# Two MoE layers: fewer gathers at the end of a layer, another order of loads, and layer 0's last block added to x on the chip

## The edit

At the end of a layer no gather, transpose, seed or low part is made for blocks that don't exist: the loops end one step (GpSimd two) earlier, and those steps are written out behind them with `ahead=False`. GpSimd waits for the gate table ahead of the first scatter, no longer ahead of the gather of block 2. SyncE loads the fourth expert before the stores of the normalised rows, seed 0 alone before seeds 1 and 2, and the fifth expert ahead of layer 1's attention weights. The reload of x goes in four transfers. The last block of layer 0 isn't scattered: its gated rows are left in `xg`, TensorE multiplies them by a one-hot matrix for each tile of x, and VectorE adds the result to the reloaded x. The last block of layer 1 is scattered straight from `xg`. The filler matmuls between the layers go from 50 to 18, behind the one-hot products, and fillers of 4 come ahead of the last second product and of the one-hot products. The end of the kernel waits for the last scatter on SyncE.

```diff
@@ -41,7 +41,7 @@
 
-BUSY_LOAD, BUSY_TOP, BUSY_LIST, BUSY_GATHER, BUSY_LAYER = 32, 28, 16, 12, 50
+BUSY_LOAD, BUSY_TOP, BUSY_LIST, BUSY_GATHER, BUSY_LAYER, BUSY_LAST = 32, 28, 16, 12, 18, 4
 XT_BANKS = (0, 1, 2, 3, 4, 6)
@@ -72,6 +72,7 @@
         self.x_in2 = sem(f"x_in2_{L}")
+        self.x_in3 = sem(f"x_in3_{L}")
         self.conv_in = sem(f"conv_in_{L}")
@@ -253,6 +254,8 @@
         silu_g = expert_io[:, 2 * C:2 * C + FFN[1].chunk * 2]
+        last_rows = [region_b[:, 512 + 128 * i + (1024 if i >= 4 else 0):][:, 0:P] for i in range(TILES)]
+        last_rel = sb("last_rel", [P, TILES])
         gcol = sb("gcol", [P, 1], I32)
@@ -288,6 +291,9 @@
         scores_dma = sem("scores_dma")
+        rows_mm = sem("rows_mm")
+        rows_added = sem("rows_added")
+        last_hot = sem("last_hot")
         stat = sem("stat")
@@ -342,7 +348,7 @@
 
-        def block_loop(eng, step, tab=None, gates=None):
+        def block_loop(eng, step, lead, tab=None, gates=None):
 
@@ -351,8 +357,10 @@
                 eng.wait_ge(tab, 3)
-            steps(eng, 2, 0, blocks, step)
-            step(blocks, last=True)
+            steps(eng, 2, lead, blocks, step)
+            for n in range(lead, 0, -1):
+                step(blocks - n, ahead=False)
+            step(blocks, ahead=False, last=True)
 
@@ -392,8 +400,9 @@
                 v = src.rearrange("(i p) c -> p i c", p=P)
-                for g, done in enumerate((lay[L].x_in0, lay[L].x_in1, lay[L].x_in2)):
-                    sp.dma_start(xres[:, 4 * g:4 * g + 4, :], v[:, 4 * g:4 * g + 4, :]).then_inc(done, 16)
+                s = lay[L]
+                for done, a, b in ((s.x_in0, 0, 2), (s.x_in1, 2, 4), (s.x_in2, 4, 8), (s.x_in3, 8, 12)):
+                    sp.dma_start(xres[:, a:b, :], v[:, a:b, :]).then_inc(done, 16)
 
@@ -467,27 +476,29 @@
                         load_expert(L, e, 0)
+                load_expert(L, SLOTS, 0)
                 dst = (mid_dram, out_rows)[L].rearrange("(i p) c -> p i c", p=P)
...
                     sp.dma_start(dst[:, 4 * g:4 * g + 4, :], xres[:, 4 * g:4 * g + 4, :]).then_inc(s.store, 16)
-                load_expert(L, SLOTS, 0)
                 sp.wait_ge(s.store, 6 * 16)
-                for e in range(SLOTS):
+                load_seed(L, 0)
+                seed_loaded()
+                for e in range(1, SLOTS):
                     load_seed(L, e)
-                for e in range(SLOTS):
+                for e in range(1, SLOTS):
                     seed_loaded()
                 expert_loaded(L, 0)
+                sp.wait_ge(s.gathered, 16)
+                load_expert(L, SLOTS + 1, 1)
+                expert_loaded(L, 1)
                 if L == 0:
...
                     load_route(1)
-                sp.wait_ge(s.gathered, 16)
-                load_expert(L, SLOTS + 1, 1)
-                expert_loaded(L, 1)
                 for e in range(SLOTS + 2, E):
@@ -500,7 +511,9 @@
                     load_x(1, mid_dram)
-            sp.wait_ge(lay[1].moe_done, 1)
+            sp.wait_ge(lay[1].tab, 2)
+            sp.wait_ge(lay[1].added, 16 * block_count(sp))
+            sp.sem_inc(lay[1].moe_done, 1)
 
@@ -587,6 +600,8 @@
                         pool.wait_ge(s.added, 16 * b)
+                    else:
+                        pool.wait_ge(s.tab, 3)
                     pool.tensor_copy(scol[:, :], col(scatter_tab, b)).then_inc(s.scol, 1)
@@ -604,19 +619,31 @@
                     pool.wait_ge(s.hot_blk, v + 2)
-                pool.wait_ge(s.tab, 3)
-
-                def step(b, last=False):
-                    if not last:
+
+                def last_scatter(b):
+                    pool.wait_ge(s.gathered, 16 * b)
+                    pool.tensor_copy(gcol[:, :], col(scatter_tab, b)).then_inc(s.scol, 1)
+                    pool.wait_ge(s.scol, b + 1)
+                    pool.wait_ge(s.e_sb, b + 1)
+                    pool.wait_ge(s.added, 16 * b)
+                    pool.sem_inc(rows_go, 1)
+                    pool.indirect_dma_start(out=acc, out_offset=bass.IndirectOffsetOnAxis(ap=gcol[:, :], axis=0),
+                                            in_=xg, in_offset=None, bounds_check=TOKENS - 1,
+                                            oob_is_err=False, compute_op=ALU.add).then_inc(s.added, 16)
+
+                def step(b, ahead=True, last=False):
+                    if ahead:
                         gather(b + 2)
-                    if after(b, 1):
+                    if last and L == 0:
+                        pool.wait_ge(s.added, 16 * (b - 1))
+                        pool.wait_ge(s.gated, b)
+                        pool.sem_inc(s.moe_done, 1)
+                    elif last:
+                        last_scatter(b - 1)
+                    elif after(b, 1):
                         scatter(b - 1)
-                    if last:
-                        pool.wait_ge(s.added, 16 * b)
-                        pool.wait_ge(s.gathered, 16 * b + 16)
-                        pool.sem_inc(s.moe_done, 1)
-
-                block_loop(pool, step)
+
+                block_loop(pool, step, 2)
 
@@ -787,7 +814,7 @@
                     for j in range(2):
-                        if L == 0 and j == 1:
+                        if L == 0 and j == 1 and ahead:
                             e_next = expert_of(b + 1)
@@ -801,6 +828,8 @@
                                                  ACT.Silu).then_inc(s.silu, 1)
+                    if not ahead:
+                        return
                     if L == 1:
@@ -811,7 +840,7 @@
                 xT_high(0)
-                block_loop(act, step, s.tab)
+                block_loop(act, step, 1, s.tab)
 
@@ -856,10 +885,22 @@
                     dve.wait_ge(lay[0].moe_done, 1)
+                def x_here(j):
+
+                    dve.wait_ge((s.x_in0, s.x_in1, s.x_in2, s.x_in2, s.x_in3, s.x_in3)[j], 16)
+                    if L == 1:
+                        tiles = slice(2 * j, 2 * j + 2)
+                        dve.wait_ge(rows_mm, j + 1)
+                        nc.vector.tensor_tensor(xres[:, tiles, :], xres[:, tiles, :],
+                                                bank[XT_BANKS[j]][:, :].rearrange("p (i c) -> p i c", i=2), ALU.add
+                                                ).then_inc(rows_added, 1)
+                        dve.wait_ge(rows_added, j + 1)
+                    sums_of(range(2 * j, 2 * j + 2))
+
                 for g in range(4):
                     if g < 3:
-                        dve.wait_ge((s.x_in0, s.x_in1, s.x_in2)[g], 16)
-                        sums_of(range(4 * g, 4 * g + 4))
+                        x_here(2 * g)
+                        x_here(2 * g + 1)
                         stats_of(range(4 * g, 4 * g + 4), LN_EPS[0])
@@ -1132,13 +1173,26 @@
 
-                def tables(b, last):
-                    pieces = None if last else piece_range(dve, b)
+                def last_onehot(b):
+
+                    nc.vector.scalar_tensor_tensor(out=last_rel[:, :], in0=tile_first[:, :], scalar=-1.0,
+                                                   in1=col(id_sb[:, 0, :], b).to_broadcast([P, TILES]),
+                                                   op0=ALU.mult, op1=ALU.add).then_inc(last_hot, 1)
+                    dve.wait_ge(last_hot, 1)
+                    for a, tiles in ((512, slice(0, 4)), (2048, slice(4, TILES))):
+                        n = tiles.stop - tiles.start
+                        nc.vector.tensor_tensor(region_b[:, a:a + n * P].rearrange("p (i t) -> p i t", i=n),
+                                                iota[:, :].unsqueeze(1).to_broadcast([P, n, P]),
+                                                last_rel[:, tiles].unsqueeze(2).to_broadcast([P, n, P]),
+                                                ALU.is_equal).then_inc(last_hot, 1)
+
+                def tables(b, ahead):
+                    pieces = piece_range(dve, b) if ahead else None
                     if after(b, 1) and not f.bias_row:
...
 
-                def step(b, last=False):
+                def step(b, ahead=True, last=False):
                     if after(b, 1):
@@ -1149,7 +1203,7 @@
                     if L == 0:
-                        pieces = tables(b, last)
+                        pieces = tables(b, ahead)
                     if L == 1 and not last:
@@ -1157,25 +1211,28 @@
                                                     ).then_inc(s.h, 1)
-                    if not last:
+                    if ahead:
                         xT_low(b + 1)
                     if L == 1:
-                        pieces = tables(b, last)
+                        pieces = tables(b, ahead)
+                    if last and L == 0:
+                        last_onehot(b - 1)
                     if after(b, 1):
...
                             dve.wait_ge(s.y_moved, b - 2)
+                        rows = xg if last else y_sb(b - 1)
                         if f.bias_row:
```

(22 more changed lines are left out.)

## The computation

```python
x = x + _L0_conv_ref(_ln_c(x), L0_conv_W_qkv, L0_conv_W_proj, L0_conv_b_proj)
t = _to_tokens(x)
t = t + _L0_ffn_ref(_ln_t(t), L0_ffn_gate_w, L0_ffn_gate_b, L0_ffn_w1, L0_ffn_b1, L0_ffn_w2, L0_ffn_b2)
x = _from_tokens(t, x)
x = x + _L1_conv_ref(_ln_c(x), L1_conv_W_qkv, L1_conv_W_proj, L1_conv_b_proj)
t = _to_tokens(x)
t = t + _L1_ffn_ref(_ln_t(t), L1_ffn_router_w, L1_ffn_W1, L1_ffn_b1, L1_ffn_W2, L1_ffn_b2)

# layer 0's experts; layer 1's have h = x @ W1 + b1 (two halves a, g) and act = a * silu(g)
for i in range(e):
    h = jax.nn.silu(xf @ w1[i] + b1[i])
    y = h @ w2[i] + b2[i]
    out = out + y * comb[:, i:i + 1]
```

## The kernel as it stood

| What | Value |
|---|---|
| time, median of 3 runs (lowest, highest) | 612.24 us (607.44, 615.18) |
| the profiled execution: its own time, its span | 610.04 us, 607.7 us |
| busy: PE, DVE, ACT, POOL | 547.5, 333.5, 335.6, 288.3 us |
| chain of waits: PE, DMA, DVE, issue | 66%, 12%, 7%, 5% of the span |
| one block of layer 0 on PE (h transposes at 108.18 and 114.91) | 6.73 us |
| loads of the seed rows on the chain, layer 0 and layer 1 | 9.21 us, 10.63 us |
| block 2's gather on the chain, layer 0 and layer 1 | 4.31 us, 2.79 us |
| last second product of layer 0, start and end | 289.78 to 295.06 us |
| first statistics of layer 1 begin | 305.19 us |
| one DVE addition onto two tiles of x in layer 0's attention (L969) | 0.59 us |
| granted clock of PE in 290 to 295 us and in 592 to 597 us | 0.50, 0.52 |
| last scatter issued by POOL | 599.38 us |

### Profiler output for the unedited kernel

The page is one execution under the profiler, slowest core; times in us unless marked ns, Lnnn a source line. Parts: engine busy times, 40 slices in busy tenths (PEclk is TensorE's granted clock), DMA queues, the critical chain, the costliest instruction groups (busy, mean ns, idle before and its releaser), DMA issues.

```text
span 607.7 us, 15574 instructions
## 1 busy us (share of the span) xinstructions
PE 547.5 (90%) x3570; PEld 480.5 (79%) x3571; DVE 333.5 (55%) x729; ACT 335.6 (55%) x608; POOL 288.3 (47%) x346
## 2 busy tenths in 40 slices
PE   8999767999999999997959997699999999999962
PEld 4887326999999899996638873389999999999962
DVE  6558873456534555562185578644566564655420
ACT  5785514566655667664166754245666566665530
POOL 4648041455654466564354350434556555554432
PEclk9999989999999999999769999799999999999985
DMA  8533686356532553325162207822364464222110
GB/s 287 148 97 73 208 299 213 76 139 153 124 57 40 143 128 58 88 35 161 32 217 66 76 5 259 310 82 42 90 165 133 120 177 118 43 72 44 31 26 9
DMA packets 48568, 70.54 MB, mean 116 GB/s; under 512 B 9048, under 2 KB 39968, under 8 KB 48544
## 3 DMA queue, kind: packets, MB, share of 16 engines
q1 hardware_dynamic: 34272, 55.87, 28.7%
q0 software_dynamic: 10944, 14.17, 13.5%
q10 hardware_dynamic: 3328, 0.20, 0.3%
HBM read 57.54 MB, written 13.73 MB: 117 GB/s over the span
## 4 chain that ended last, share of the span: by engine, by line
PE 66%; DMA 12%; DVE 7%; issue 5%; ACT 3%; POOL 3%; SPq 1%; POOLq 1%; DVEq 0%; ACTq 0%
PE banks L1185 16%; PE banks L1187 15%; PE banks L1186 15%; PE banks L1393 6%; PE banks L1224 5%; DMA seed_rows<-in_L_ffn_b_dram 3%; DMA expert_io<-xn_dram,gcol 3%; DVE stats L831 2%; PE banks L1362 2%; PE banks L1298 2%; DMA mid_dram<-expert_io,scol 1%; DMA xres<-in_x_dram 1%; PE banks L1235 1%; DVE xres L969 1%; DMA out_dram<-expert_io,scol 1%
## 5 line engine op out<-in xcount | busy, mean ns | idle before, releaser
L1185 PE MATMUL banks<-w_hi,hT_hi 128*128 (+2 forms) x392 | 119.2, 304 | 6.1 <-DVE hT_lo L1147 6.1
L1185 PE MATMUL banks<-w_hi,xT_hi 128*128 x336 | 119.6, 356 | 5.4 <-DVE xT_lo L1088 3.4
L1187 PE MATMUL banks<-w_hi,xT_lo 128*128 x336 | 115.0, 342 | 0.0
L1186 PE MATMUL banks<-w_lo,xT_hi 128*128 x336 | 114.5, 341 | 0.0
L1187 PE MATMUL banks<-w_hi,hT_lo 128*128 (+2 forms) x392 | 114.1, 291 | 0.0
L1186 PE MATMUL banks<-w_lo,hT_hi 128*128 (+2 forms) x392 | 114.0, 291 | 0.0
L760 ACT COPY banks<-seed_rows 128x1024 f32 (+1 forms) x58 | 66.8, 1151 | 35.4 <-SPq L421 31.0
L1185 PEld LDWEIGHTS banks<-w_hi,hT_hi 128*128 128x128 f32 (+2 forms) x392 | 78.0, 199 | 8.0 <-issue 6.5
L563 POOL TENSOR_TENSOR w_lo<-raw,w_hi 128x1024 fp32r<-128x1024 f32 (+1 forms) x24 | 60.4, 2539 | 47.8 <-ACT w_hi L639 47.8
L1186 PEld LDWEIGHTS banks<-w_lo,hT_hi 128*128 128x128 f32 (+2 forms) x392 | 78.5, 200 | 0.0
L583 POOL DMA_INDIRECT expert_io<-xn_dram,gcol x56 | 56.8, 1015 | 45.7 <-POOL gcol L579 43.6
(11 more groups left out here) (196 smaller groups left out, 915.7 us busy)
## 6 DMA issues: line engine op xcount, KB each, us to landing
raw<-in_L_ffn_w_dram SPq DMA_DIRECT2D x32, 512.0 KB, 3.9
raw<-in_L_ffn_W_dram SPq DMA_DIRECT2D x16, 672.0 KB, 4.0
raw<-in_L_ffn_W_dram SPq DMA_DIRECT2D x16, 336.0 KB, 3.8
seed_rows<-in_L_ffn_b_dram SPq DMA_DIRECT2D x8, 672.0 KB
seed_rows<-in_L_ffn_b_dram SPq DMA_DIRECT2D x8, 512.0 KB
xn_dram<-raw SPq DMA_DIRECT2D x6, 512.0 KB, 3.0
xres<-in_x_dram SPq DMA_DIRECT2D x3, 512.0 KB, 4.5
wqkv<-in_L_conv_W_qkv_dram SPq DMA_DIRECT2D x2, 768.0 KB, 5.6
```

The source lines that it names most:

```text
L1185: pe.matmul(out, hi, w_high, start=first, stop=False, skip_group_check=onto)
L1186: pe.matmul(out, hi, w_low, start=False, stop=False, skip_group_check=onto)
L1187: return pe.matmul(out, lo, w_high, start=False, stop=last, skip_group_check=onto)
```

## On the chip

Change in run time: -2.8%.

The kernel with the change takes 594.26 us (median of 4, 592.25 to 595.42), the kernel before 611.54 us in the same runs (607.44 to 615.18). The ratio is 0.9716, with a 95% interval of 0.9646 to 0.9786. The profiled execution's span went from 607.7 to 590.5 us.

The account below looks back on a forecast made before the run. TensorE was taken to bound the expert stages at 6.73 us a block; starts 5, seam 6.5 and end 4 summed to 15.5 us off 612.24, middle 597 us, likeliest 596, range 587 to 605 us.

Parts of the forecast that it names:

- The two starts: Starts of both layers' expert stages: dropping GpSimd's hold and loading seed 0 alone were to gain 5 us in sum.
- the hold of GpSimd: Layer 0's start: block 2's gather was held by the gate table; dropping that was to give about 2.5 us.
- the same hold: Layer 1's start: dropping the gate-table wait, where the same gather took 2.79 us, was to give about 1.5 us.
- The order of the loads: Both starts: loading seed 0 alone was to give 0.5 us a layer, as first rows and seeds arrive together.
- The seam: Between the layers: about 6 us from gather, scatter and reload less one-hot additions, 1 more with filler; summed as 6.5 us.
- The useless gather: At the seam: a gather of 5.58 us goes, of which TensorE waits some 1.5 us.
- Fillers that hold the clock: At the seam: 1 us more gained if the filler holds the clock.
- The end: End of the kernel: without transpose, register loads, gather and copy, 4 us were to be gained.
- The stall of 2.01 us: At the end: TensorE stood 2.01 us at the loop's exit before a transpose nobody needs.
- The feared exit stalls of the unrolled steps: Opposing case: extra unrolled steps each cost a stall like 2.01 us on three engines, eating seam and end; 613 us.

## Afterwards

### Why the prediction was right, and where it was not

The kernel was forecast at 596 us and takes 594.3: the end was right, and the terms of the sum partly not. The main cause of the gain is that TensorE stands far less at the two starts of the expert stages (7.3 of the 17.2 us of the span, 5.6 of them in layer 0, where it had stood 3.54 us for the rows of block 2) and at the two ends of their loops, where waits of 2.0 to 3.3 us are now under 0.5 us, and that its clock no longer falls in those waits. Two parts, each put back alone, take back about half of the gain: GpSimd's wait for the gate table ahead of that gather (602.5 us, 8.2 more) and the order of the loads (603.8 us, 9.5 more). Both act on the same arrival of rows, and they don't add: in the traces the first lengthens layer 0's start by 5.1 to 6.4 us and the second by 1.7 to 3.0, more together than the 5.6 that the change gained there. The second takes 4.1 us more in layer 1's start. What is left of the two amounts lies for the most part in stages that neither was meant to touch, 2.0 us in layer 1's attention and 3.0 ahead of the first gather, and isn't explained.

- **The two starts, forecast 5 us.** Stage by stage they gained 5.6 us in layer 0 and 1.7 in layer 1. In layer 0 the hold of GpSimd was rightly found, but priced at 2.5 us, too low. The whole wait of 3.54 us went, and behind it the second product had run on at 0.72 granted clock over 6 us, between the two levels of 1.2 and 2.4 GHz, which cost about 1.5 us more (4.65 us from block 2's transpose to the next h transposes, against 3.09 us after the change). The Trainium skill, "TensorE: Matmul & The Clock Gate", section "HAM oscillation — how this bites in real kernels", describes such a kernel, where each wait for DMA leaves the work behind it to start on the low clock; the trace agrees, with 0.72 after the wait and 1.00 without it. In layer 1 the same hold was priced at 1.5 us and was worth nothing: TensorE had stood only 0.16 us for those rows, and with the hold put back alone the start took 18.4 us, where kernels without it took 18.0 to 18.5. The 2.79 us that the gather had on the chain of waits were not a wait of TensorE's. What layer 1's start gained came with the order of the loads.
- **The order of the loads, forecast 0.5 us a layer.** This was the step that failed most. It looked only at whether seeds or rows come first, and took the arrival of the rows as fixed. With the old order put back alone the rows of layer 1's first gather arrived after 4.9 us in place of 3.0, with 2 MB of the fourth expert and then 2 MB of seeds issued from 12 us before that gather; its start took 22.1 us in place of 18.0, layer 0's 19.7 in place of 16.7, and the kernel 603.8 us. The kernel before, with the same order, had 19.8 us in layer 1, so what the order costs there varies from one trace to the next. The Trainium skill, "DMA: Bandwidth & Descriptors", section "Issuing engines are not separate DMA queues", says that DMAs run on the same 16 engines and interleave, whichever engine issues them; by the slower arrival of GpSimd's gather behind SyncE's loads, the trace agrees.
- **The seam, forecast 6.5 us.** From layer 0's first block to layer 1's gather 5.6 us were gained, but not by the mechanism named. The forecast took the last scatter (3.14 us) and the reload of x (4.05 us) off the path in exchange for six additions of the last block's rows, formed by one-hot products on the chip. Without these, the last block scattered as ever, the kernel took 594.9 us: the addition is worth nothing that can be told from zero. The reload can't begin before the scatter of block 26 has landed, 3.9 us after the last product, so it isn't hidden under that product; only its own first rows come sooner, and 4.1 us of additions take that back. What did shorten the seam is VectorE's loop ending one step earlier. Its exit (2.46 us, ahead of the last block's `hT_lo`, the low part that TensorE's last product needs) stood between the transposes of the last block's h and that product; now it falls where TensorE has a first product to run. The wait there went from 3.30 to 0.35 us and the product from 5.30 us at half clock to 2.97. With the ends alone changed in the kernel before, the stretch from the last h transposes to layer 1's gather took 97.3 us, against 97.1 with everything and 101.1 before. The useless gather, forecast at 1.5 us, was no gain by itself: with the ends alone changed TensorE stood 1.46 us at nearly the same place all the same, and layer 0's loop took 177.5 us, before 177.4. That wait is 0.49 us after the whole change, and 1.51 us with the register loads of the next point but one put back.
- **Fillers that hold the clock, forecast up to 1 us.** Without them the kernel took 594.4 us and the clock stayed at 1.00. They do nothing.
- **The end, forecast 4 us.** 2.5 us were gained in layer 1's loop and 2.6 behind it. The stall of 2.01 us was read as that of a useless transpose with register loads. Taking out the transpose and the other useless work left it at 2.03 us. Moving back behind the loop only the two loads that fetch the last experts' numbers from a table into TensorE's registers brought it back (2.03 us in place of 0.45, and 599.1 us for the kernel), so they are its cause. Of the kernel's 4.8 us the trace places 2.0 in that loop. Leaving out the copy ahead of the last scatter was rightly counted as a gain, of about 0.9 us: that scatter goes out 0.95 us after the one before it has landed, and 1.81 us after where the copy is still made.

That the errors nearly cancelled is why the sum came out close, and that was luck: the two starts together and the end were forecast too small, the hold in layer 1, the one-hot addition and the fillers too large. The feared exit stalls of the unrolled steps did appear on VectorE (2.49 us at 275.22), but beside a product of TensorE's.

Open remains why one scatter at the seam is slow. It takes 7.46 us and starts at 269.12, while SyncE issues layer 1's first expert of 2 MB (267.60 to 269.73 us); in six further traces the scatter at that place takes 7.41 to 7.89 us, always behind such a load, and the one ahead of it 3.8 to 3.9 us. That the load delays it is argued from these times and wasn't tried. It matters, as the reload waits for this chain of scatters: with the register loads behind the loop TensorE's last product came 1 us later and the seam still ended no later.

### What to carry to other kernels

Price a wait of TensorE at its length plus what the next product loses at half clock, and take its length from TensorE's own idle time, not from the length of the transfer. Before you count a transfer as taken off the path, look for the transfer ahead of it that the same consumer needs: here the reload kept waiting for the scatter of one block earlier. And table reads into registers belong ahead of a loop, not behind it, where nothing covers them.

### What the runs showed of the hardware

- TensorE's clock fell with waits of 4.70 and 3.54 us (0.72 granted over the next 6 us), 3.30 us (0.50), 2.76 us (0.52) and 2.01 to 2.03 us (0.72 and 0.57 in the windows that hold them), and stayed at 1.00 with waits of 1.65, 1.46, 1.22, 0.45 and 0.35 us, and with one of 2.00 us ahead of block 2's transpose in the kernel with the ends alone changed. Two waits of 1.86 and 1.88 us with 0.44 us of work between them were followed by 0.79 over 8 us. So waits of about 2 us fell on either side. Four fillers in a wait of 1.2 us changed nothing.
- Two register loads with their table address behind TensorE's loop left it standing for 2.03 us; without them 0.45 us of that exit remained.
- The last accumulating scatters of layer 0 landed 2.95 to 4.67 us after their start, and one of the same size after 7.41 to 7.89 us, in seven traces, where a 2 MB load was being issued. That the load is the cause wasn't tried.
- The clock in layer 1's attention is not the same in every trace, though nothing was changed there: 0.71 granted in one and 0.88 in another over the same 15 us of work, and 72.9 us for the stretch to the gather in the first, against 70.6 to 71.1 us in the seven others.
